# Graph transformer layer: the source normaliser looked up in two row halves of TensorE, and the bias row added by TensorE

### What is the reference?

```python
xn = layernorm(x)                        # x: 6250 x 256
proj_s, proj_t = xn @ W_s.T, xn @ W_t.T  # graph attention over 100000 edges, sorted by dst
z = leaky_relu(proj_s[src] + proj_t[dst], 0.2)
e = z @ W_attn[0]
e_exp = exp(e - segment_max(e, src)[src])
alpha = e_exp / segment_sum(e_exp, src)[src]          # the normaliser, by source node
agg = segment_sum(xn[src] * alpha[:, None], dst)      # the message pass
gnn = agg @ W_fc.T + b_fc
mix = linear_attention(xn; w_qkv, 8 heads) @ w_out.T + b_out
x = x + gnn + mix
# then a top-1 mixture of 8 experts (capacity 1.25), added to x
out = x + gate * (relu(h @ w1[e] + b1[e]) @ w2[e] + b2[e])   # h = layernorm(x)
```

### Which lines change?

The table of reciprocals is stored as `tab_wide`: partitions 0 to 63 and again 64 to 127 hold the nodes of low place 0 to 63 in the first 49 columns and those of 64 to 127 in the next 49. The low one-hot has 64 rows for the low six source bits; the even columns of a half use rows 0 to 63 and the odd columns rows 64 to 127, so that one compare of half the width serves both. Each look-up on TensorE contracts over 64 rows and gives 98 columns, the two sides in different PSUM banks. The high place is changed once to high + 49 where the seventh bit is set (`wide_places`), and VectorE's pick reads 98 columns. The bytes of low places are stored side by side for the even and odd columns, by twice as many stores, and each half loads them at half the width. The bias row enters PSUM by a matmul over one row ahead of `mix_tile`, and `add_bias` of VectorE goes.

```diff
@@ -124,6 +124,10 @@
     SLOTS = CT * P
     DC = D // P
     TABW = 3 * NT
+    LOW = P // 2
+    SIDES = P // LOW
+    WIDE = SIDES * NT
+    BYTES = SIDES * HALF // 4
     ROWW = D + 2
     ROWM = D + 2
     NODEW = ZW + ROWW
@@ -398,9 +402,10 @@
                         sp.dma_start(dst_rows[0, 0:FULL_B * P * P].rearrange("(b p c) -> p b c", p=P, c=P), dst_byte[:, 0:FULL_B, :]).then_inc(s_edges, 16)
                         sp.dma_start(dst_rows[0, FULL_B * P * P:ET * P].rearrange("(p c) -> p c", c=P), dst_byte[0:ET - FULL_B * P, FULL_B, :]).then_inc(s_edges, 16)
                     n = min(P, ET - b * P)
-                    by_place = lo_rows[0, b * P * P:(b * P + n) * P].rearrange("(k j g c) -> j k g c", j=HALF // GROUPS_W, g=GROUPS_W, c=P)
+                    by_side = lo_rows[0, b * P * P:(b * P + n) * P].rearrange("(k s j g c) -> j s k g c", s=SIDES, j=HALF // GROUPS_W, g=GROUPS_W // SIDES, c=P)
                     for j in range(HALF // GROUPS_W):
-                        sp.dma_start(by_place[j, :, :, :], lo_f[j:n:HALF // GROUPS_W, b, :]).then_inc(s_edges, 16)
+                        for s in range(SIDES):
+                            sp.dma_start(by_side[j, s, :, :, :], lo_f[s * HALF // GROUPS_W + j:n:SIDES * HALF // GROUPS_W, b, :]).then_inc(s_edges, 16)
 
                 def clear_rows(n):
                     sp.dma_start(moe_in[n * CLEARED * P:(n + 1) * CLEARED * P, :].rearrange("(t p) c -> p t c", p=P),
@@ -424,7 +429,7 @@
                 for i in range(PAIRS_T):
                     store_late(i)
                 sp.wait_ge(s_zt, 16 * 6)
-                sp.wait_ge(s_edges, 16 * (8 + 2 * (FULL_B + 1)))
+                sp.wait_ge(s_edges, 16 * (8 + BYTES * (FULL_B + 1)))
                 for r in range(PROJ):
                     sp.wait_ge(s_st[r], W1_AT[r])
 
@@ -500,7 +505,7 @@
                     if n == 0:
                         v.wait_ge(s_edges, 96)
                         dve.done(v.tensor_copy(raw_f, raw_e))
-                        dve.done(v.tensor_scalar(raw_lo, raw_e[:, 0, :, :], P - 1, None, ALU.bitwise_and))
+                        dve.done(v.tensor_scalar(raw_lo, raw_e[:, 0, :, :], LOW - 1, None, ALU.bitwise_and))
                     elif n == 1:
                         dve.wait()
                         dve.done(v.tensor_copy(lo_f, raw_lo))
@@ -514,7 +519,7 @@
                 def edge_block(b):
                     n = min(P, ET - b * P)
                     if b == 0:
-                        v.wait_ge(s_edges, 16 * (8 + 2 * (FULL_B + 1)))
+                        v.wait_ge(s_edges, 16 * (8 + BYTES * (FULL_B + 1)))
                         dve.done(v.memset(attr[:, 0, ET:EC], PAD_NODE))
                         dve.done(v.memset(dst_f[:, ET:EC], PAD_NODE))
                     v.wait_ge(s_et, b + 1)
@@ -936,25 +941,27 @@
         sums_sb = [m.take(D) for _ in range(2)]
         place_id = m.take(HALVES)
         row_shift = m.take(1)
-        lo_hotT = [m.take(HALF * P) for _ in range(2)]
-        sel = m.take(HALF, NT)
+        lo_hots_all = m.take(2 * HALF // SIDES * P)
+        lo_hotT = [lo_hots_all[:, h * HALF // SIDES * P:(h + 1) * HALF // SIDES * P] for h in range(2)]
+        sel = m.take(HALF, WIDE)
+        row_low = m.take(1)
         rsum_e = [m.take(HALF) for _ in range(2)]
         wide_alpha = [m.take(HALF) for _ in range(2)]
+        mixed = m.take(DC, D)
+        logits = m.take(G, NE)
+        expos = m.take(G, NE)
+        tmp = m.take(G, NE)
         xs = m.take(XS, D)
         hT = m.take(H_RING, D)
-        mixed = m.take(DC, D)
         bias_all = m.take(D)
         mean_var = m.take(2, 2 * G)
         variance = m.take(G)
         rstd = m.take(2, G)
         off_h = m.take(2, G)
         scratch_b = m.take(G)
-        logits = m.take(G, NE)
-        expos = m.take(G, NE)
         chosen = m.take(NE, G + 1)
         upto = m.take(NE, G + 1)
         carry = m.take(NE, G + 1)
-        tmp = m.take(G, NE)
         stats = m.take(6)
         red = m.take(G)
         prob = m.take(G)
@@ -977,11 +984,22 @@
         W2_AT = NT * D - 2 * FT * D
         assert m.at <= W2_AT
         m = Arena(w3T[:, :, :].rearrange("p c j -> p (c j)"), DC * 3 * D)
-        lo_row = [m.take(HALF * P // 4).bitcast(U8) for _ in range(R3)]
+        lo_row = [m.take(HALF // SIDES * P // 4).bitcast(U8) for _ in range(R3)]
 
         def looked_up(k):
 
             return HALF if k < EARLY else keep_of(k)
+
+        def low_columns(k):
+
+            return (looked_up(k) + SIDES - 1) // SIDES * P
+
+        def low_bytes(k):
+
+            by_side = lo_rows[0, k * HALF * P:(k + 1) * HALF * P].rearrange("(s c) -> s c", s=SIDES)[:, 0:low_columns(k)]
+            return by_side.unsqueeze(1).to_broadcast([SIDES, LOW, low_columns(k)])
+
+        tab_wide = count_i[:, 0:WIDE].bitcast(F32)
 
         s_rows = [sem(f"rows_in{i}") for i in range(PASS)]
         s_half, s_kin, s_lor = s_rows[0:R3], s_rows[R3:2 * R3], s_rows[2 * R3:3 * R3]
@@ -1211,6 +1229,10 @@
                     second_part(HALVES - 1)
                     tables(HALVES - 1)
                     pe.wait_ge(s_tread, HALVES + 1)
+                    for side in range(SIDES):
+                        for part in range(SIDES):
+                            pe.matmul(psum[side * LOW:(side + 1) * LOW, 0, P + part * HIS:P + (part + 1) * HIS], turned_sum[:, part * LOW:(part + 1) * LOW], join,
+                                      start=True, stop=True, tile_position=(0, side * LOW))
                     pe.matmul(psum[:, 0, 0:HIS], turned_sum, join, start=True, stop=True).then_inc(s_tab, 1)
                     pe.wait_ge(s_foldc, 1)
                     for q in range(PAIRS):
@@ -1313,6 +1335,12 @@
                         wait(v, s_tread, k)
                         v.scalar_tensor_tensor(out=turned_sum, in0=turned_sum, scalar=scale_w[k % 2], in1=psum[:, 7, TABLE], op0=ALU.mult,
                                                op1=ALU.add).then_inc(s_tread, 1)
+
+                    def wide_places(first, last):
+                        wait(v, s_hot, 3 * (last // HALF))
+                        low, high = attr[:, 2, first:last], attr[:, 1, first:last]
+                        dve.then(v.tensor_scalar(low, low, LOW - 0.5, float(NT), ALU.is_gt, ALU.mult))
+                        dve.done(v.tensor_tensor(high, high, low, ALU.add))
 
                     def mix_norms(i, n):
                         if n == 0:
@@ -1393,10 +1421,12 @@
                         if k % 2 == 0:
                             mix_values(k // 2)
                         if k == HALVES - 3:
+                            wide_places(0, HALF * (k + 1))
                             wait(v, s_kst[(HALVES - 4) % RING], 16 * ((HALVES - 4) // RING + 1))
                             dve.then(v.memset(same_head, 0.0))
                             for q in range(P // DH):
                                 dve.done(v.memset(same_head[q * DH:(q + 1) * DH, q * DH:(q + 1) * DH], 1.0 / N))
+                    wide_places(HALF * (HALVES - 2), ET)
                     dve.wait()
                     v.wait_ge(s_dots, PASSES)
                     v.tensor_tensor(dotsT, psum[:, 6, :].rearrange("p (q j) -> p q j", j=P), same_head.unsqueeze(1).to_broadcast([P, PAIRS, P]),
@@ -1407,7 +1437,10 @@
                     dve.wait()
                     v.sem_inc(s_tread, 1)
                     v.wait_ge(s_tab, HALVES + 1)
+                    parts = psum[:, 0, P:P + SIDES * HIS].rearrange("p (s n) -> p s n", s=SIDES)[:, :, 0:NT]
+                    dve.done(v.tensor_scalar(tab_wide.rearrange("p (s n) -> p s n", s=SIDES), parts, 1.0 / BIG, None, ALU.max))
                     dve.then(v.tensor_copy(tab_sum[:, :], psum[:, 0, 0:NT]))
+                    dve.done(v.reciprocal(tab_wide, tab_wide))
                 with v.Else():
                     dve = Steps(v, s_path2)
 
@@ -1530,8 +1563,7 @@
                         if k + 2 < HALVES:
                             fetch(k + 2)
                     for k in range(R3):
-                        n = looked_up(k) * P
-                        sp.dma_start(lo_row[k % R3][:, 0:n], lo_rows[0, k * HALF * P:k * HALF * P + n].partition_broadcast(P)).then_inc(s_lor[k % R3], 16)
+                        sp.dma_start(lo_row[k % R3][:, 0:low_columns(k)], low_bytes(k)).then_inc(s_lor[k % R3], 16)
                     sp.wait_ge(s_zero, 16 * ZEROED)
                     for r in range(RING):
                         sp.wait_ge(s_kst[r], 16 * len(range(r, HALVES, RING)))
@@ -1619,6 +1651,10 @@
         def batch_logits(b):
 
             return psum[:, (ROUTE_BANK, LOOK_BANK[0], LOOK_BANK[1])[max(0, b - BATCHES + 3)], 0:SIZES[b] * NE]
+
+        def look_psum(u):
+
+            return psum[:, LOOK_BANK[u % SIDES], u // SIDES * WIDE:(u // SIDES + 1) * WIDE]
 
         def hT_bank(t):
 
@@ -1958,8 +1993,9 @@
                 with pe.If(windowed(pe) > 0):
                     def mix_tile(m):
                         wait(pe, s_xr, m - 1)
```

(33 more changed lines are left out.)

### Where does the old version spend its time?

How to read it: one execution, slowest core, us unless ns; L and a number is a source line. 1 busy time by engine, 2 the same in 40 slices (tenths; PEclk the granted TensorE clock), 3 DMA queues, 4 the chain that set the end, 5 groups by cost and what they waited for, 6 DMA issues and landing times. The chain is left out here.

```text
span 2104.8 us, 44477 instructions
## 1 busy us (share of the span) xinstructions
PE 1825.8 (87%) x11807; PEld 1297.6 (62%) x11807; DVE 1496.7 (71%) x6667; ACT 772.6 (37%) x3715; POOL 1164.9 (55%) x1187
## 2 busy tenths in 40 slices
PE   7896888888888888888788789999999499999996
PEld 3464555555555555555455555666666399999996
DVE  7865888887887787878787667888788533433343
ACT  5564454544443444444444201111121133333332
POOL 0033777777777777777777466666555322223222
PEclk9998998998998888999999779999899699999998
DMA  7876888888898988888888698999988566655650
GB/s 234 258 241 187 253 259 246 260 250 250 274 279 267 279 271 270 272 271 273 271 271 265 142 332 297 319 331 322 319 302 291 196 220 195 207 195 195 203 179 26
DMA packets 294754, 524.88 MB, mean 249 GB/s; under 512 B 57616, under 2 KB 206514, under 8 KB 294364
## 3 DMA queue, kind: packets, MB, share of 16 engines
q1 hardware_dynamic: 220364, 297.73, 43.5%
q0 software_dynamic: 74128, 224.16, 35.0%
HBM read 404.15 MB, written 121.21 MB: 250 GB/s over the span
## 5 line engine op out<-in xcount | busy, mean ns | idle before, releaser
L333 POOL DMA_INDIRECT pool_mem<-node_tab,edges x592 | 582.7, 984 | 339.8 <-issue 173.7
L1805 POOL DMA_INDIRECT main<-node_tab,edges x230 | 230.3, 1001 | 186.5 <-PE psum L1975 110.2
L1135 PE MATMUL psum<-main 32*128 32x258 f32 x1568 | 217.1, 469 | 73.6 <-DVE main L1263 72.9
L1145 PE MATMUL psum<-pool_mem,ident 128*128 128x258 f32 x592 | 196.7, 461 | 36.2 <-DMA pool_mem<-node_tab,edges 36.1
L1039 ACT ACTIVATE main<-score_all,neg_max 128x8 f32<-128x8 f32 x98 | 29.6, 302 | 524.8 <-DVE neg_max L1294 516.2
L333 POOL DMA_INDIRECT main<-node_tab,edges x192 | 186.7, 972 | 58.5 <-issue 56.7
L2839 POOL DMA_INDIRECT out_dram<-pool_mem x56 | 56.9, 1016 | 281.1 <-DVE pool_mem L2936 281.1
L2869 PEld LDWEIGHTS psum<-pool_mem,main 128*128 128x128 f32 x1792 | 210.3, 193 | 3.3 <-issue 0.5
L2869 PE MATMUL psum<-pool_mem,main 128*128 128x128 f32 x1792 | 210.6, 276 | 0.1
L1168 PE MATMUL psum<-wkvT,main 128*128 128x512 f32 x392 | 199.8, 635 | 11.1 <-ACT main L1049 10.8
L1045 ACT ACTIVATE main<-main 128x64 f32<-128x64 f32 x784 | 197.9, 334 | 23.8 <-DVE main L1308 23.5
(11 more groups left out here) (285 smaller groups left out, 3484.1 us busy)
## 6 DMA issues: line engine op xcount, KB each, us to landing
main<-in_L_ffn_w_dram SPq DMA_DIRECT2D x64, 1024.0 KB, 5.6
main<-kept_rows SPq DMA_DIRECT2D x64, 768.0 KB, 7.4
kept_rows<-pool_mem SPq DMA_DIRECT2D x48, 768.0 KB, 5.7
main<-kept_rows SPq DMA_DIRECT2D x34, 640.0 KB, 6.9
kept_rows<-pool_mem SPq DMA_DIRECT2D x26, 640.0 KB, 5.2
node_tab<-pool_mem SPq DMA_DIRECT2D x49, 258.0 KB, 3.1
main<-proj_t SPq DMA_DIRECT2D x392, 32.2 KB
kept_rows<-main SPq DMA_DIRECT2D x16, 768.0 KB
```

The costliest lines, as they stand in the source:

```text
L333: g.indirect_dma_start(source_rows(k, u, ZW + D), None, node_tab, bass.IndirectOffsetOnAxis(ap=edges[:, 0, HALF * k + u:HALF * k + u + 1], ...
L1135: mm = pe.matmul(psum[:, Z_BANK[q], 0:ZW], hot_T[h][rows_q, j * P:(j + 1) * P], t_win[rows_q, h, :], start=True, stop=(pair in BY_VECTOR), ...
L1145: pe.matmul(psum[:, Z_BANK[u % GROUPS_W], 0:ZW], ident[:, :], source_rows(k, u, ZW), start=False, stop=True).then_inc(s_z, 1)
L1805: g.indirect_dma_start(rows_g(k)[:, u - keep_of(k), 0:n], None, node_tab, bass.IndirectOffsetOnAxis(ap=edges[:, 0, HALF * k + u:HALF * k + ...
```

### What were the times without the change?

| what | value |
|---|---|
| time, median of 3 runs | 2101.62 us (2097.41 to 2119.34) |
| span of the profiled execution | 2104.8 us |
| busy over the span: TensorE, VectorE, GpSimd, ScalarE | 87%, 71%, 55%, 37% |
| 1300 to 1400 us: TensorE, VectorE busy; DMA share | 93.73 us, 84.30 us; 0.96 |
| 1400 to 1500 us: TensorE, VectorE busy; DMA share | 92.11 us, 90.23 us; 0.97 |
| 1500 to 1600 us: TensorE, VectorE busy; DMA share | 90.83 us, 79.72 us; 0.87 |
| 1680 us to the end (experts): TensorE, VectorE busy; DMA share | 408.24 of 424 us, 160.54 us; 0.54 |

### Faster or slower?

The kernel now needs 1.8% more time.

The changed kernel takes 2140.9 us (2139.7 to 2143.65, 4 runs) where the kernel before takes 2099.97 us (median of 4 runs, one more than in the table above): ratio 1.0184, interval 1.0145 to 1.0223, 41 us slower. The forecast was 2086 us, 15 us faster. The profiled execution spans 2137.8 us, 33.0 us more than that of before (2104.8).

What follows compares the result with a forecast made beforehand. It took VectorE to set the pace of the message pass: -19 us there, +4 us from stalls, +4 us ahead of the pass, and -4 us from a shorter loop, so -15 us: 2086 us, range 2066 to 2106 us.

Steps and rivals of the forecast that it cites:

- The DMA step: Message pass: source bytes halve but as many packets remain, so stalls of up to 12.4 us mostly stay, eating 4 us.
- VectorE's terms: Message pass: wider look-up reads +28 us, half-width one-hots about -27 us, bias additions -20.5 us; net about -19 us.
- The picks of the high place: VectorE, message pass: 566 look-ups reading 98 columns instead of 49 gain 0.05 us each, +28 us.
- The one-hots of half the width: VectorE, message pass: building one-hot rows at half width, at 0.77 ns a column, saves about 27 us.
- The bias: VectorE, message pass: dropping the bias additions saves 20.5 us.
- The weight loads of the look-ups: TensorE, message pass: 0.128 us each at full height; if row halves overlap, up to 70 us go, half counted.
- The look-up on the chain: TensorE, message pass: its 1.54 us a half on the chain of waits should fall to 0.9 to 1.2 us.
- The bias matmuls: TensorE, message pass: 98 added passes at 0.31 us each, +30 us.
- The pace of the message pass: Message pass: VectorE sets the pace after the change, gaining 0.2 us a half, -19 us.
- the shorter loop: Message pass: the shorter loop of look-up and pick may give 4 us more.
- What comes ahead of the pass: Before the message pass: wider table and reciprocal 1 us, rewriting places 2 us, 14 more stores 1 us after hiding.
- The way to a slower kernel: Message pass: picks +45 us and row halves in sequence, 0.15 us longer a half, about 2120 us; slower by over 1%: 0.08.

### Why was the prediction wrong?

The main cause of the 41 us, stated outright: each load of the low source places ran on two DMA engines instead of sixteen, because its source pattern got an outer dimension of two. Two runs show that the pattern is the cause. With the same 128 packets of 384 B issued as two transfers of 64 partitions, the changed kernel took 2108.0 us for 2140.9, or 1.0025 of the time before instead of 1.0184. With the loads of the kernel before given an outer dimension of two and nothing else changed, that kernel took 2224.7 us for 2105.1, a ratio of 1.058. The packets show the small number of engines: at most 4 packets of these loads overlap with an outer dimension of two, 14 to 18 without it; and in the kernel before this pattern alone takes away exactly 14 of the queue's 4 B packets a load, as 2 engines for 16 would. That the two engines became the slowest part of the message pass is worked out from packet durations (below); no record names an engine.

Point by point:

- **The DMA step failed.** The prediction said that the source bytes halve, that as many packets remain, and that the waits for these bytes, of up to 12.4 us each, mostly stay and eat 4 us of the gain. It counted bytes and packets and took their spread over the engines as given. VectorE's wait for these bytes grew from 7.3 us in 3 waits (1200 to 1680 us) to 54.0 us in 39, and the look-ups took 23.5 us longer from first to last where 19 us less was forecast. At the median packet durations of the trace, 22 ns each, 64 packets a half on one engine make 1.32 us where an even spread makes 0.17 us; with 3.17 us of other transfers that is 4.49 us, close to the measured 4.69 us a half. The DMA share of 0.97 from 1400 to 1500 us, which the prediction quoted, was a sign that little room was there.
- **VectorE's terms.** The picks of the high place, now 98 columns wide: forecast +28 us, measured 142.0 - 113.2 = +29 us. The one-hots of half the width: forecast -27 us, measured 40.7 - 60.3 = -20 us, since the 384-column form took 433 ns where the slope taken from wider forms leads to 377. The bias: -20.5 us, as forecast. Together -11 us instead of -19.
- **TensorE's terms.** The weight loads of the look-ups fell from 0.128 to 81.9/1132 = 0.072 us each, so the two row halves overlap; half of the possible gain of 70 us had been counted, and 63 us came. The look-up's matmuls fell as well, from 157.1 to 99.3 us, with twice the columns. The look-up on the chain was forecast to fall from 1.54 us a half to 0.9 to 1.2: its pieces of 12 matmuls average 1.64 us before and 1.04 us changed. The bias matmuls took 38.2 us where 30 were counted; the mean granted clock of about 0.88 from 1300 to 1600 us accounts for some 4 of the 8 us.
- **The pace of the message pass.** The forecast for the pass was -19 us: -19 from VectorE, -4 from the shorter loop, +4 from stalls. It could be tested only once the loads were spread: the look-ups then took 421.5 us for 436.3, 15 us less. Two profiles of kernels with the same message pass (the second with its stores at the start cut in two) were 5.7 us apart, so this is a size and not a fine measure.
- **What comes ahead of the pass.** Forecast 4 us, of which 1 us for the 14 more stores. Measured 8.5 us, and 14.3 us in the kernel with spread loads. 6.3 us of the 8.5 are there at the start of stage two, and VectorE waits 6.4 us for the stores, which SyncE issues one after the other at about 0.6 us each, where it waited 1.0 us before. Splitting the stores in the kernel before moved the start of stage two by 3.6 us. The rest of the late start is not settled, nor why the kernel with spread loads starts its pass 5.8 us later than the changed one; the kernel that differs from it by the bias alone, which acts only later, starts 7.0 us later than before, so single profiles differ here by some 7 us.
- **The bias.** With spread loads, putting it back on VectorE gave 2098.8 us for 2108.0, ratios to before of 0.9974 and 1.0025 whose intervals just meet. It gained nothing on TensorE. The prediction had VectorE set the pace and counted all 20.5 us of the additions as gain. That step is not borne out: the look-ups took 419.0 us with the additions on VectorE and 421.5 without, while TensorE lost the bias matmuls (36.4 us). What sets the pace once the loads are spread stays open.

With the loads spread, what the pass gains and what is lost ahead of it cancel: 1.0025 of the time before. The way to a slower kernel that the prediction named, picks of 0.08 us more each and row halves one after the other, did not happen: the picks grew by 0.05 us and the halves overlap.

### What carries over to other kernels?

When a change alters the shape of a DMA and not only its size, work out which engines the packets fall on before counting bytes: here an outer dimension of 64 or 128 on both sides spread the packets, an outer dimension of 2 on one side did not, and two transfers of 64 partitions put it right. A mean DMA share can fall while two engines are full; the sign here was a small transfer that landed late again and again, with packets that hardly overlapped. The check is cheap, as the same bytes can be moved by another pattern with all else left alone.

### What did the runs show of the hardware that I had not expected?

- The loads of low places, 80 or 96 KB in 94 of the 98 halves, given an outer dimension of two in the kernel before, cost 5.8% of a kernel of 2105 us, while the mean share of the DMA engines went from 0.97 to 0.83 from 1400 to 1500 us.
- Other transfers paid too. The packets of the gathers (4128 B) took 188 ns in the mean from 1300 to 1600 us in the kernel before, 234 ns in the changed one, 285 ns with the other pattern in the kernel before, and 188 ns again with spread loads, while the median from first to last look-up stayed at about 160 ns in the kernel before and in the changed one. From issue to landing, the loads of kept rows of 768 KB took 7.4 us in the median before and 9.6 us in the changed kernel.
- TensorE's mean granted clock from 1400 to 1500 us was 1.00 before, 0.88 in the changed kernel, and 0.71 with the other pattern in the kernel before, in the order of the waits for the loads (7.3, 54.0 and 83.5 us). It is not the waits alone: with spread loads and the bias on VectorE it was 0.90, with TensorE busy for 87.56 us of the 100. The same 196 matmuls of the mixed tiles were busy for 69.2 us in the changed kernel where they had been for 60.5.
- With the pattern of the loads as the only difference, the 4 B packets of their queue went from 17168 to 15796, exactly 14 fewer for each of the 98 loads. A count of this kind shows how many engines a transfer has, if each closes its share with one such packet; no other record here says it.
